# Loads, idle matmuls, gate buffers and instruction order of an eight-core two-layer block kernel

## The edit

- The router weights, a narrow selector (16 columns) and the expert numbers come as one float32 array, `tables`, in one load. The wide selection table and the bfloat16 identity are no longer loaded; GpSimd copies them from `tables` and from the float32 identity.
- ScalarE's queue now carries the first gate chunk, `ident` and `tables`. All other first weight chunks are on SyncE's queue, ahead of the convolution weights.
- The activated gates have four buffers in place of two, in memory of their own.
- The idle matmuls use a zero tile in place of the gate row or the mask. After the 16 at the start there were 71, in 17 groups of 1 to 12; now there are 34, in 17 groups of 2, written to the gate bank, each group behind a wait only for a set early step's Silu (step 0, 1, 12 or 42).
- All of AT is new, so every engine has another order.

```diff
-HDEEP, HHDEEP = 3, 4
+ADEEP, HDEEP, HHDEEP = 4, 3, 4
...
-IDLE = {"early": [4, 3, 6, 10], "mid": [12, 4, 3, 1], "late": [2, 2, 3, 3, 5, 4, 3, 4, 2]}
+IDLE = [
+        (0, 2), (0, 2), (0, 2), (1, 2), (12, 2), (12, 2), (12, 2), (12, 2), (12, 2), (12, 2), (12, 2), (42, 2), (42, 2), (42, 2), (42, 2),
+        (42, 2), (42, 2)]
...
+    "identb": [12.14],
+    "sel": [12.54],
...
-    "idle_early": [8.603, 10.148, 12.348, 14.483],
-    "idle_mid": [59.553, 62.643, 67.433, 71.758],
-    "idle_late": [152.998, 157.608, 159.538, 161.638, 164.618, 175.353, 177.698, 179.448, 181.908],
+    "idle": [10.38, 10.81, 11.67, 13.61, 58.80, 59.23, 59.57, 61.66, 62.01, 69.72, 72.68, 165.80, 166.23, 171.32, 174.88, 175.32, 175.75],
...
-        ident, identb = sb("ident", [P, P]), sb("identb", [P, P], BF16)
+        ident, identb, zeros = sb("ident", [P, P]), sb("identb", [P, P], BF16), sb("zeros", [P, 512], BF16)
...
+        NEXP = sum(EXPERT_TABLE.values())
+        tables = sb("tables", [P, 2 * E0 + NEXP])
+        wr, selp, experts = {"F0": tables[:, 0:E0], "F1": sb("wr1", [P, E1])}, tables[:, E0:2 * E0], tables[:, 2 * E0:2 * E0 + NEXP]
         wrs = {"F0": sb("wrs0", [P, 2, E0], F16), "F1": sb("wrs1", [P, 2, E1], F16)}
-        rb, experts = sb("rb", [P, E1]), sb("experts", [P, sum(EXPERT_TABLE.values())])
+        rb = sb("rb", [P, E1])
...
-        eact, eh = work_mem.take([P, 2, 512]), work_mem.take([P, HDEEP, 512])
+        eact, eh = sb("eact", [P, ADEEP, 512]), work_mem.take([P, HDEEP, 512])
...
             sp.dma_start(x[:, 0:ST, :], x_dram[:, 0]).then_inc(x_loaded[0], 16)
-            load(sp, "wr0", wr["F0"], wr0_loaded)
-            load(sp, "ident", ident, ident_loaded)
             sp.dma_start(x[:, ST:2 * ST, :], x_dram[:, 1]).then_inc(x_loaded[1], 16)
+            load_first(sp, "w1u", 0)
             load_first(sp, "w1g", 1)
             load_first(sp, "w1u", 1)
             load_first(sp, "w2", 0)
+            load_first(sp, "w2", 1)
             load(sp, "convw", convw, conv_loaded)
             load(sp, "win1", win1, conv_loaded)
...
+            def gates_widened():
+                yield AT["identb"][0]
+                pool.wait_ge(ident_loaded, 16)
+                pool.tensor_copy(identb[:, :], ident[:, :]).then_inc(identb_ready, 1)
+                yield AT["sel"][0]
+                pool.wait_ge(tables_loaded, 16)
+                pool.tensor_copy(sel[:, :].rearrange("p (e i) -> p e i", i=I0), selp.unsqueeze(2).broadcast_to([P, E0, I0])).then_inc(sel_ready, 1)
...
             load_first(act, "w1g", 0)
-            load_first(act, "w1u", 0)
-            load(act, "sel0", sel, sel_loaded)
-            for n, dst in ROUTER:
-                load(act, n, dst, router_loaded)
-            load_first(act, "w2", 1)
+            load(act, "ident", ident, ident_loaded)
+            load(act, "tables", tables, tables_loaded)
             act.wait_ge(zeroed, FILLS)
...
                     act.wait_ge(S["e_a_ready"], g + 1)
-                    if g >= 2:
-                        act.wait_ge(S["e_h_ready"], g - 1)
+                    if g >= ADEEP:
+                        act.wait_ge(S["e_h_ready"], g - ADEEP + 1)
                     func, scale = (ACT.Tanh, 0.5 / WSCALE) if g in BY_TANH else (ACT.Silu, 1.0 / WSCALE)
-                    act.activation(eact[:, g % 2, 0:st.width], gate_of(g)[:, 0:st.width], func, scale=scale).then_inc(S["e_act_ready"], 1)
+                    act.activation(eact[:, g % ADEEP, 0:st.width], gate_of(g)[:, 0:st.width], func, scale=scale).then_inc(S["e_act_ready"], 1)
...
-            def zero_products(n):
+            def zero_products(bank, n):
 
                 for _ in range(n):
-                    nc.tensor.matmul(idle_bank[:, :], gT[:, 0:P], gT[:, :], start=True, stop=True)
-
-            zero_products(FILL_START)
+                    nc.tensor.matmul(bank, zeros[:, 0:P], zeros[:, :], start=True, stop=True)
+
+            zero_products(idle_bank, FILL_START)
             pe.wait_ge(ident_loaded, 16)
 
-            def idle_early():
-                for i, n in enumerate(IDLE["early"]):
-                    yield AT["idle_early"][i]
-                    zero_products(n)
-
-            def idle_mid():
-
-                for i, n in enumerate(IDLE["mid"]):
-                    yield AT["idle_mid"][i]
-                    pe.wait_ge(attn_loaded, ALL_ATTN)
-                    wait_gate_bank(pe, NSEQ * PER_STAGE["F0"])
-                    for _ in range(n):
-                        nc.tensor.matmul(gate_bank, identb[:, :], maskq[:, :], start=True, stop=True)
-
-            def idle_late():
-
-                for i, n in enumerate(IDLE["late"]):
-                    yield AT["idle_late"][i]
-                    wait_gate_bank(pe, NSEQ * (PER_STAGE["F0"] * 2 + PER_STAGE["F1"]))
-                    for _ in range(n):
-                        nc.tensor.matmul(gate_bank, identb[:, :], maskq[:, :], start=True, stop=True)
+            def idle():
+
+                for i, (g, n) in enumerate(IDLE):
+                    yield AT["idle"][i]
+                    if g:
+                        wait_gate_bank(pe, g)
+                    zero_products(gate_of(g), n)
...
-                            pe.wait_ge(router_loaded, ALL_ROUTER)
+                            pe.wait_ge(identb_ready, 1)
...
-                            pe.wait_ge(sel_loaded, 16)
+                            pe.wait_ge(sel_ready, 1)
...
-    arrays["identb"] = np.eye(P).astype(bf)
-    arrays["experts"] = np.broadcast_to(np.concatenate([(k * r + np.arange(k + 1)) for k in EXPERT_ROW.values() for r in range(3)]).astype(np.float32),
+    experts = np.broadcast_to(np.concatenate([(k * r + np.arange(k + 1)) for k in EXPERT_ROW.values() for r in range(3)]).astype(np.float32),
                                         (P, sum(EXPERT_TABLE.values())))
-    for name, e, i in (("sel0", E0, I0),):
-        s = np.tile(np.repeat(np.eye(e), i, axis=1), (3, 1))
-        arrays[name] = cat(s, np.zeros((P - 3 * e, e * i))).astype(bf)
+    selp = cat(np.tile(np.eye(E0, dtype=np.float32), (3, 1)), np.zeros((P - 3 * E0, E0), np.float32))
+    arrays["tables"] = np.concatenate([a["L0_ffn_Wg"].T, selp, experts], axis=1).astype(np.float32)
```

More of the change, by code:

```diff
@@ L84 @@
 F1_FIRST = next(g for g, st in enumerate(STEPS) if st.kind == "F1")
-IDLE = {"early": [4, 3, 6, 10], "mid": [12, 4, 3, 1], "late": [2, 2, 3, 3, 5, 4, 3, 4, 2]}
+IDLE = [
+        (0, 2), (0, 2), (0, 2), (1, 2), (12, 2), (12, 2), (12, 2), (12, 2), (12, 2), (12, 2), (12, 2), (42, 2), (42, 2), (42, 2), (42, 2),
+        (42, 2), (42, 2)]
 AT = {
[L90 to L117, removed]
[9 rows of a table removed]
-    "act": [11.04, 15.45, 20.12, 21.88, 23.51, 26.04, 27.90, 39.52, 41.57, 44.86, 49.09, 54.00, 77.58, 81.21, 83.87, 88.05, 89.59, 90.90, 94.58,
[11 rows of a table removed]
[L139 to L147, removed]
[3 rows of a table removed]
[L151 to L175, removed]
-    "decay": [53.02, 53.51, 74.29, 75.15],
-    "mt": [53.67, 54.28, 75.39, 76.00],
-    "mu2": [53.93, 74.93],
-    "gelu": [54.81, 75.81],
-    "myd": [55.08, 76.74],
-    "xsd": [51.94, 73.55],
-    "myoff": [54.59, 76.25],
-    "hm": [57.11, 78.77],
-    "hstats": [58.97, 81.10],
-    "hrstd": [60.53, 82.66],
-    "hn": [61.86, 83.74],
-    "hnT": [62.64, 84.52],
-    "hnTc": [64.42, 85.64],
-    "my": [65.05, 86.27],
-    "madd": [66.86, 87.39],
-    "bias": [142.32, 204.55],
-    "project": [137.83, 167.56],
-    "values": [157.60, 166.20],
-    "vcopy": [158.52, 168.55],
-    "vlo": [162.34, 173.94],
-    "rope": [139.37, 169.10],
-    "sum": [140.71, 170.44],
-    "qkhi": [141.44, 171.18],
-    "qklo": [142.12, 172.19],
-    "spread0": [140.46, 171.61],
-    "spread1": [142.88, 172.93],
-    "shi": [143.32, 173.37],
-    "slo": [144.86, 174.47],
-    "qcopy": [145.52, 175.13],
-    "kcopy": [145.96, 175.57],
-    "first": [147.22, 148.08, 150.26, 152.66, 152.99, 156.08, 176.83, 177.69, 179.44, 182.72, 183.71, 186.09],
-    "reduce": [148.24, 149.38, 151.40, 153.15, 154.82, 157.07, 178.18, 179.32, 181.46, 183.18, 184.70, 187.19],
-    "second": [154.41, 158.67, 161.30, 161.63, 163.75, 166.64, 184.57, 187.61, 191.59, 192.58, 194.79, 196.97],
-    "exp": [155.40, 159.66, 161.76, 164.38, 166.49, 167.63, 185.56, 188.60, 192.18, 194.51, 196.35, 198.68],
-    "exphi": [157.60, 160.95, 162.68, 165.57, 167.56, 169.69, 186.48, 189.52, 193.10, 195.43, 197.76, 199.60],
-    "plo": [158.67, 162.22, 164.30, 166.64, 168.83, 171.05, 187.55, 190.75, 194.93, 197.01, 199.09, 201.17],
-    "pv": [162.89, 168.87, 169.48, 170.09, 171.00, 172.32, 193.57, 194.18, 197.83, 199.19, 201.80, 202.44],
-    "negate": [150.65, 158.34, 180.71, 188.46],
-    "maxT": [150.85, 159.53, 180.91, 189.28],
-    "maxcopy": [151.97, 160.65, 182.67, 190.44],
-    "norm": [173.14, 203.26],
-    "heads": [174.25, 204.40],
-    "oTa": [174.73, 204.88],
-    "mixed": [175.35, 205.45],
-    "add": [176.71, 206.42],
-    "idle_early": [8.603, 10.148, 12.348, 14.483],
```

(145 more changed lines are left out.)

## The computation

```python
x = x + 0.5 * moe16(layernorm(x))      # F0: 16 experts, inner width 88, top 2, gates by softmax
x = x + mixer(layernorm(x))            # M: projections, a 4-tap channel convolution, state-space scan, gelu gate, norm
x = x + 0.5 * moe16(layernorm(x))      # F0 again, same weights
x = x + 0.5 * moe8(layernorm(x))       # F1: 8 routed experts and a shared one, inner width 256, top 2 by sigmoid
x = x + attention(layernorm(x))        # A: 16 heads of 8, rotary, distance bias, causal, output projection
x = x + 0.5 * moe8(layernorm(x))       # F1 again, same weights

def expert(x, Wg, Wu, Wd):
    return (silu(x @ Wg) * (x @ Wu)) @ Wd
```

## The kernel as it stood

| what | before |
|---|---|
| time, median of three runs | 240.22 us (238.07 to 266.89) |
| time of the profiled execution | 238.34 us |
| its span, slowest of 8 cores | 236.5 us (235.3 to 236.5) |
| PE busy | 224.6 us (95%), 2483 matmuls |
| DVE, ACT, POOL busy | 180.2, 148.1, 135.0 us |
| chain that ended last | PE 81%, DVE 9%, ACT 4%, issue 3%, DMA 2% |
| one 128 x 512 subtraction on POOL (L707) | 1,141 ns |
| wide table sel, on ScalarE's queue | 352 KB, 6.9 us to landing |
| bfloat16 identity, same queue | 32 KB, 9.4 us to landing |

### Profiler output for the unedited kernel

How to read it: one execution, slowest core, us unless ns; L and a number is a source line. 1 busy time by engine, 2 the same in 40 slices (tenths; PEclk the granted TensorE clock), 3 DMA queues, 4 the chain that set the end, 5 groups by cost and what they waited for, 6 DMA issues and landing times.

```text
span 236.5 us, 6401 instructions; the slowest of 8 cores (235.3 to 236.5 us)
## 1 busy us (share of the span) xinstructions
PE 224.6 (95%) x2483; PEld 174.3 (74%) x2483; DVE 180.2 (76%) x538; ACT 148.1 (63%) x256; POOL 135.0 (57%) x148
## 2 busy tenths in 40 slices
PE   6989999999999889999999999998899999999994
PEld 2357967878686668789998997664775677989993
DVE  1589876787688888787777887986639975877875
ACT  3367428999877766375655643669511699866561
POOL 2143551697679768488656642445601099965861
PEclk9999999999999999999999999999959999999999
DMA  5998788000000005000000000000000000000000
GB/s 134 290 349 240 173 285 315 9 4 0 3 1 0 3 6 174 0 4 1 3 0 3 0 4 3 0 3 0 3 3 0 3 0 6 3 3 0 25 0 25
DMA packets 7037, 12.28 MB, mean 52 GB/s; under 512 B 2272, under 2 KB 5088, under 8 KB 6496
## 3 DMA queue, kind: packets, MB, share of 16 engines
q1 hardware_dynamic: 6144, 10.48, 14.5%
q10 hardware_dynamic: 864, 1.40, 2.2%
HBM read 11.61 MB, written 0.26 MB: 50 GB/s over the span
## 4 chain that ended last, share of the span: by engine, by line
PE 81%; DVE 9%; ACT 4%; issue 3%; DMA 2%; POOL 0%; DVEq 0%; ACTq 0%; POOLq 0%
PE set L1469 29%; PE bO L1525 14%; PE set L1564 3%; PE set L1652 3%; PE set L1656 3%; PE set L1422 2%; PE bT L1761 2%; PE set L1677 2%; DVE work_mem L1144 2%; PE set L1389 2%; PE set L1504 2%; DMA x<-x_dram 2%; PE set L1397 2%; PE set L1623 2%; PE set L1612 1%
## 5 line engine op out<-in xcount | busy, mean ns | idle before, releaser
L707 POOL TENSOR_TENSOR work_mem<-work_mem 128x512 f16<-128x512 f32 (+1 forms) x59 | 66.8, 1141 | 43.9 <-ACT work_mem L866 43.8
L857 ACT ACTIVATE work_mem<-set 128x512 f32<-128x512 f32 (+1 forms) x60 | 34.6, 578 | 27.1 <-PE set L1469 25.0
L866 ACT ACTIVATE work_mem<-work_mem 128x512 f16<-128x512 f32 (+1 forms) x60 | 36.4, 614 | 14.1 <-DVE work_mem L1144 10.0
L1144 DVE TENSOR_TENSOR work_mem<-work_mem,set 128x512 f32<-128x512 f32 (+1 forms) x53 | 35.4, 669 | 10.5 <-PE set L1469 6.4
L772 POOL TENSOR_TENSOR seq_mem<-work_mem,seq_mem 128x1024 f16<-128x1024 f32 x9 | 19.1, 2132 | 13.2 <-ACT seq_mem L947 12.7
L1525 PE MATMUL bO<-w2F1hi,work_mem 128*128 128x128 f16 x248 | 24.0, 219 | 0.1
L675 POOL TENSOR_TENSOR rstd<-vpe,neghalf 128x2 f32<-128x2 f32 x12 | 8.5, 707 | 22.0 <-DVE vpe L1032 22.0
L1205 DVE SCALAR_TENSOR_TENSOR x<-bO,rgate,x 128x128 f32<-128x128 f32 x56 | 16.9, 345 | 2.8 <-PE bO L1525 2.6
L1163 DVE TENSOR_TENSOR work_mem<-work_mem,set 128x512 f32<-128x512 f32 (+1 forms) x24 | 15.4, 640 | 3.8 <-PE set L1504 3.2
L1525 PEld LDWEIGHTS bO<-w2F1hi,work_mem 128*128 128x128 f16 x248 | 17.1, 98 | 1.3 <-DVE x L1205 0.3
L834 ACT ACTIVATE xn<-x,shift,rstd 128x128 f32<-128x128 f32 x24 | 10.5, 485 | 10.1 <-DVE shift L1046 10.1
(11 more groups left out here) (276 smaller groups left out, 592.6 us busy)
## 6 DMA issues: line engine op xcount, KB each, us to landing
conv_mem<-convw_dram SPq DMA_DIRECT2D x1, 2304.0 KB, 15.2
stage_mem<-w1g_dram SPq DMA_DIRECT2D x1, 1152.0 KB, 10.0
stage_mem<-w1u_dram SPq DMA_DIRECT2D x1, 1152.0 KB, 12.1
stage_mem<-w_dram SPq DMA_DIRECT2D x1, 1152.0 KB, 14.6
conv_mem<-spreadm_dram SPq DMA_DIRECT2D x1, 512.0 KB, 4.3
stage_mem<-w1g_dram SPq DMA_DIRECT2D x1, 448.0 KB, 9.2
stage_mem<-w1u_dram SPq DMA_DIRECT2D x1, 448.0 KB, 12.8
stage_mem<-w_dram ACTq DMA_DIRECT2D x1, 448.0 KB, 13.0
```

The source lines that it names most:

```text
L707: pool.tensor_tensor(ehh[1][:, g % HHDEEP, 0:w], eh[:, g % HDEEP, 0:w], ehh[0][:, g % HHDEEP, 0:w], ALU.subtract)\
L857: act.activation(eact[:, g % 2, 0:st.width], gate_of(g)[:, 0:st.width], func, scale=scale).then_inc(S["e_act_ready"], 1)
L866: act.activation(ehh[0][:, g % HHDEEP, 0:w], eh[:, g % HDEEP, 0:w], ACT.Copy).then_inc(S["e_hhi_ready"], 1)
L1144: return dve.tensor_tensor(dst, act_of(g), up, ALU.mult)
```

## Measured

Change in run time: +2.3%.

The changed kernel took 244.37 us, the median of four runs (242.96 to 246.49), against 239.44 us for the kernel before (four runs, the three above and one more). The ratio is 1.0233, 95% interval 1.0122 to 1.0343: it is slower, and whether by more than 2% is within the interval.

A forecast was written before the change was run, and what follows sets the result against it. It took the kernel as bound by TensorE's in-order stream, PE busy 95% of the span. 238.3 - 4.0 (idle matmuls) - 1.0 (order) + 0.7 (copies) = 234.0 us; it predicted 234.2 us, range 230.0 to 239.5.

The forecast's parts named there:

- the gain put on the order: Gate phases: Silu running ahead through four gate buffers acts on a 0.9 us PE wait; with the new order, 1.0 us gained.
- the start itself hardly moves: Kernel start: the load of the first rows and the normalisation behind it stay, so hardly any change in time.
- Half of the 37 idle matmuls that went: PE's stream: removing 37 fills at 0.216 us each is worth at most 8.0 us; half counted, 4.0 us gained.
- GpSimd's two widening copies: On POOL before the first gates: estimated 3.1 us for 1,408 columns, most fitting in free time; 0.7 us charged.
- The strongest way to the other side: First gate phase and between mixer halves: fewer fills, two more low-clock stretches, delayed gates, 245 us; slower by over 2%: 0.12.

## Review

### Why the prediction was wrong

The forecast was 234.2 us, a gain (its sum, from a single run of 238.3 us, gives 234.0); the measured time is 244.37 us, a loss of 2.3%.

The main cause of the loss is the new order of instructions on ScalarE and GpSimd. With the old order and the old numbers of idle matmuls put back and all else of the change kept, the kernel took 239.92 us (ratio 1.0073). Keeping the new order and moving three things in it brought it to 238.59 us, 0.3% above the kernel before. The three are:

- GpSimd made two low halves of late weights just as VectorE normalised the mixer's second sequence. The two VectorE operations took 3.37 us instead of 0.73, and PE stood 2.2 us. Moving them away alone gave 2.0 to 2.5 us.
- ScalarE's conversion of the first late weights stood ahead of the mixer's first normalisation and waited 2.6 to 6.2 us for a transfer that landed at 37.7 us. Moving it back gave no clear gain alone (244.25 us), and about 1.3 us beside the first move (240.53 us).
- ScalarE's conversion of the router weights stood ahead of the very first normalisation and waited 3.2 to 4.7 us for the combined table. Moving it back gave another 1.9 us.

Behind the PE gaps of these places the granted clock fell to the 1.2 GHz level on some cores, which cost 1.1 to 1.6 us each time; the core with none of these falls ended at 236.8 us, the slowest with two of them at 242.3.

Point by point:

- The step that failed is the gain put on the order: "with the new order I count 1.0 us". In place of that, the new order with its idle matmuls cost 1.6 of the 2.3%. It credited the order as a whole, without asking for each moved instruction on an in-order engine what it waits for and when that is there. Both halves could be looked up: the key that sorts the first late conversion went from 40.01 to 32.10 in the full diff, and in the trace of before its transfer was issued at 27.5 us and took 10.0 us to land. ScalarE had finished what stands ahead of it at 32 us, so it had to wait some 5 us.
- That the start itself hardly moves failed too. The first rows were there as before (VectorE began on them at 5.4 us, before at 5.2), but the first normalisation moved from 7.40 to 9.08 us on the slowest cores, behind the router weights.
- Half of the 37 idle matmuls that went, 4.0 us, was to come back. PE's busy time did fall by 5.0 us, but little of it reached the end, even with the three places mended. Some came back in the attention: from its first row transposes to those of the last F1 the slowest core of the changed kernel took 46.3 us in place of 48.3. In the first 20 us PE was busy 16.56 us before and 14.37 us in the mended kernel, while its second row transposes came 1.4 us later (16.5 against 15.1 us), so fewer idle matmuls gained nothing there. With the new order, 37 more of them cost 4 to 5 us; what they cost at their old places was not measured. Five cores of the mended kernel ended at 234.5 to 235.7 us. On the other three the clock in the attention stayed down longer (0.74 of full over 160 to 180 us on the slowest, against 0.83), and they ended at 236.3 to 236.7, where the kernel before ended at 236.5. The slowest core counts, so the gain is given back there.
- GpSimd's two widening copies were put at 3.1 us and charged 0.7. They took 0.29 and 1.36 us. Their own effect was not isolated, nor that of the four gate buffers or of the loads; with the old order put back, all of these together cost 0.7%, some 1.6 us. About 1.0 us of it is a term that the sum did not have: a group of idle matmuls that now waits for a Silu, on all eight cores.
- The strongest way to the other side, 245 us by two more clock drops, named the symptom and nearly the time. Drops came at 10 to 20, 40 to 50 and 85 to 97 us. But it blamed the smaller number of idle matmuls, so that its number comes close is in part luck. With all 71 put back at the new places the kernel took 248 to 249 us, at a mean granted clock of 0.974, as in the changed kernel (0.968 to 0.976). The drops at 40 to 50 and 85 to 97 us went from all eight cores when the blocked operations in front of them were moved. For those at 10 to 20 us the evidence is thinner: one core of eight had one before the last move and none after it.

One more thing made the loss larger. Eight cores with nearly the same gaps do not all get the drop, and the time is that of the unluckiest. In the timed runs the mean span of the cores was 240.3 us and the slowest 242.8, 2.5 us apart; before the two were 0.9 us apart (235.9 and 236.8).
